# A two-layer graph network on one core: DVE operands moved from SBUF to PSUM, and a mask with them

## The chip, the cores and the metric

One core of a Trainium2 chip runs the whole program in one launch. The metric is the device time of that launch in microseconds (us), smaller is better. Engines are named as the profile names them: PE is the matrix engine, PEld its weight loads, DVE the vector engine, ACT the scalar engine, POOL the GpSimd engine, SP the engine that here only issues transfers. SBUF is the working memory of 128 partitions, PSUM the smaller memory (8 banks a partition) into which PE writes.

## What is computed

There are 50,000 nodes with 96 channels and 25,000 edges, sorted by destination. All is float32.

```
h = relu(layernorm(x));   x = x + layer0(h);   h = relu(layernorm(x));   x = x + layer1(h)
layer0: msg = relu(h[src] + edge_attr_96 @ We.T + be);  aggr = segment_sum(msg, dst)
        relu(((1+eps) h + aggr) @ W1.T + b1) @ W2.T + b2
layer1: node = BN(relu(h @ Wn + bn));  ef = BN(relu(edge_attr_4 @ We + be))
        m = BN(relu(concat(h[src], h[dst], ef) @ Wm + bm));  segment_sum(m, dst) + node
```

BN normalises over all rows (mean and variance of each channel), so the node features of layer 1 need a first pass that makes `u = relu(h @ Wn + bn)` with its sum and sum of squares, and a second one that adds the scaled `u` to `x`.

## The kernel before

The nodes lie in 98 groups of 512 rows (`G` = 4 tiles of 128 rows by 96 channels, so 128 x 384 elements a group), the edges in 49 groups of 512. `x` stays in SBUF all the time (`k.R`). There are four phases, with a barrier of all engines between them.

**edge_phase_0** (L186) runs 49 pipelined steps. A step of POOL issues 4 gathers of source rows (L331) and 4 scatter-adds of message sums to DRAM (L345), two and two in turn, each an indirect DMA; a pair of scatters waits until the pair before has landed (L343). DVE takes layer-norm statistics (L408, L410), compares destinations for the 0/1 matrices `S` that merge rows of one destination inside a pair of tiles (L419), and searches duplicates (L447): for each edge it counts the earlier edges with the same destination, by a compare of the destination row with the edge's own one, times a 0/1 mask `first` (128 x 2 x 256, in SBUF), summed into `earlier`. All of this stands on DVE in one written order.

**node_phase** (L538) is the MLP of layer 0 over 98 groups.

**edge_phase_1** (L794) runs `STEPS` = 53 steps t, unrolled in Python. Each step has parts of edge work and four slots `v`, and each slot, for t up to 24, holds one node group (98 slots in all): the u stage. Of the node work in a slot n:

- PE (`node`, L1159): 4 matmuls of group n-1 from `h1T` to `ps_u` (L1166, after the copy of group n-1 and the relu of group n-2), then 4 transposes of group n to `ps_hT[n % 2]` (L1174);
- ACT (`node`, L1078): copy of `ps_hT` to `h1T` (L1084), relu of `ps_u` to `u_sb` in SBUF (L1091), square of `u_sb` to `u_sq` in SBUF (L1095);
- DVE (`u_sums`, L980): two slots behind PE's transposes, it adds `u_sb` (L992) and `u_sq` (L998) to the running sums `u_sum`, all in SBUF;
- SP (`node`, L885): stores `u_sb` to DRAM and loads a later group of `h1`.

At t = 25 (`BN_AT`) the statistics are closed, and at t = 26 (`Y_AT`) the y stage begins, eight groups a step, two in each slot (`features`, L1010): DVE multiplies a group of u, loaded again by SP into the four buffers of `node_in`, in place by the scale row `a_row` (L1004, all SBUF), and adds it to `k.R` (L1008, all SBUF). The y stage takes 98 groups, so 13 steps.

The edge work of a step, beside the node slots: POOL gathers 8 x 128 rows of `h` (L936: source and destination rows, for t up to 48) and scatters 4 x 128 rows of sums of group t-4 (L790, for the first 34 groups; the other groups are held in SBUF and are scattered behind the gathers, in edge_phase_1 for three of them and in final_phase for the rest). A scatter pair waits for the pair before (L786) and for ACT's copy of the sums (L945); a gather waits until PE has transposed the rows that lay in its buffer four groups ago (L932). PE transposes the rows (L1148), multiplies (L1185 to L1187), transposes the message (L1208) and merges by `S` (L1155). DVE copies one PSUM tile (L1054), copies the message (L1062) with its statistics (L1063), and makes `S` by four compares of 128 x 256 elements (L1041, int32 row against a per-partition number, SBUF to SBUF). ACT copies and activates (L1104, L1111), and copies the sums (L1129), after the scatters of two groups before have landed (L1119).

**final_phase** (L1229) drains the held scatters on POOL, loads the sums block by block once all scatters into the block have landed, multiplies, and adds to `k.R` from PSUM (L1305), then stores.

The wait that the code prescribes for the slots of PE:

```
pe.wait_ge(hT_out, u + 1)
if u >= 1:
    pe.wait_ge(u_relu, u)
for j in range(G):
    last = T.matmul(ps_u[:, j, :], h1T[:, u % 2, j * P:(j + 1) * P], k.w_node[:, :], ...)
```

Of the kernel before, what the change touches and what calls it, by code (L numbers as in the profile page):

```python
# [33 lines left out]
ALU = mybir.AluOpType  # L34
# [6 lines left out]
G = 4  # L41
# [144 lines left out]
def edge_phase_0(nc, d, k):  # L186
    with Phase(nc, "e0") as ph:
# [35 lines left out]
        ps_ef = [ph.ps(f"ef{s}", [C, W]) for s in range(2)]  # L223

# [23 lines left out]
        with nc.Block() as block:  # L248
# [113 lines left out]
            def _(dve):  # L362
# [13 lines left out]
                dve.wait_ge(masks_made, 5)  # L376
                V.tensor_copy(dumpf[:, :], dumpi[:, :]).then_inc(rows_made, 1)
# [8 lines left out]
                def step(t):  # L386
# [53 lines left out]
                    if t.live(4):  # L440
# [3 lines left out]
                        for j in range(G):  # L444
# [3 lines left out]
                                                          first[:, j % 2, 0:n], ALU.is_equal, ALU.mult, accum_out=earlier[:, s, j:j + 1])  # L448
# [345 lines left out]
def edge_phase_1(nc, d, k):  # L794
    with Phase(nc, "e1") as ph:
# [15 lines left out]
        a_row = ph.sb("scale_row", [P, C])  # L811
# [9 lines left out]
        u_sq = k.hold[:, 5 * G * C:6 * G * C].rearrange("p (t c) -> p t c", c=C)  # L821
        h1T = k.hold[0:C1, 6 * G * C:6 * G * C + 2 * W].rearrange("p (v w) -> p v w", w=W)
        node_in = k.hold[:, NODE_IN:NODE_IN + 4 * G * C].rearrange("p (v t c) -> p v t c", t=G, c=C)
        assert 6 * G * C + 2 * W <= NODE_IN and NODE_IN + 4 * G * C <= HELD * G * C1
# [8 lines left out]
        ps_hT = [ph.ps(f"hT{s}", [P, W]) for s in range(2)]  # L833
        ps_u = ph.ps("u", [P, G, C])

# [11 lines left out]
        summed, stat, std_made, row_made, a_made = (ph.sem(n) for n in ("summed", "stat", "std_made", "row_made", "a_made"))  # L847
# [23 lines left out]
        with nc.Block() as block:  # L871

            @block.sync
            def _(sp):
# [77 lines left out]
            def _(dve):  # L952
# [15 lines left out]
                V.reduce_max(top[:, :], ps_hT[0][0:PAIRS, 0:P], AX.X).then_inc(need_dve, 1)  # L968
# [11 lines left out]
                def u_sums(t, v):  # L980
                    u = u_at(t, v, 2)
# [9 lines left out]
                    for r, ts in parts:  # L991
                        last = V.tensor_tensor(u_sum[0:r, 0, ts, :], u_sum[0:r, 0, ts, :], u_sb[0:r, u % 3, ts, :], ALU.add)  # L992
# [458 lines left out]
```

## Time and profile before

| | us |
|---|---|
| time, median of 3 runs (lowest to highest) | 2138.54 (2134.43 to 2140.14) |
| time of the profiled execution | 2141.41 |
| its span, first to last instruction | 2139.4 |
| POOL busy | 1529.6 (71%) |
| PE busy | 1415.7 (66%) |
| DVE busy | 1041.4 (49%) |
| ACT busy | 673.6 (31%) |

Where a row gives a count xN, its first number of us is the time from the first start to the last end, or the sum, as the heading of the view says. On DVE two instructions in a row overlap a little in the records, so a record of 0.55 us stands for a shorter step from start to start.

### The profile page before, as it was taken

The page shows a single profiled execution, that of the slowest core. Times are in us where ns is not written, and L with a number is a line of the kernel's source. Part 1 is how long each engine was busy: PE and PEld are TensorE (multiplying, and loading weights), DVE is VectorE, ACT ScalarE, POOL GpSimd, SP SyncE. Part 2 cuts the span into 40 slices and gives each one's busy share as a digit, 9 for nine tenths or more (in the row PEclk, how much of TensorE's full clock was granted, in tenths as well). Part 3 has the DMA queues.
Part 4 walks back from the last instruction along what each step waited for, and adds up shares of the span by engine and source line. Part 5 has one row for each costly group of instructions (what it writes and reads, how often), then busy time and mean ns, then how long its engine had stood idle before and what let it go on. Part 6 is the DMA issues. An engine that isn't in the chain of part 4 may idle for free. (4 is left out here: it accounts for less than half of the span.)

```text
span 2139.4 us, 30047 instructions
## 1 busy us (share of the span) xinstructions
PE 1415.7 (66%) x7082; PEld 1098.3 (51%) x7082; DVE 1041.4 (49%) x4072; ACT 673.6 (31%) x1524; POOL 1529.6 (71%) x1291
## 2 busy tenths in 40 slices
PE   1866666666665188778588787877534445775991
PEld 0655555555555055555467676765322223445991
DVE  3555555555554299999545333433534441322430
ACT  1222222222221078788555433432000001111440
POOL 4488888888885577767558788877888887764334
PEclk9999555555555599999789777776666666886995
DMA  8755554444543355555467665654544443325992
GB/s 310 244 109 108 108 108 108 108 108 108 109 108 54 62 187 192 196 196 198 136 171 190 139 143 137 146 140 95 134 116 102 110 112 64 82 59 148 314 281 35
DMA packets 211616, 298.28 MB, mean 139 GB/s; under 512 B 82980, under 2 KB 146084, under 8 KB 211528
## 3 DMA queue, kind: packets, MB, share of 16 engines
q1 hardware_dynamic: 129208, 229.62, 33.7%
q0 software_dynamic: 75264, 48.33, 17.1%
q10 hardware_dynamic: 7056, 19.27, 2.4%
q8 instruction: 41, 0.67, 0.1%
q14 instruction: 47, 0.39, 0.1%
HBM read 171.26 MB, written 125.84 MB: 139 GB/s over the span
## 5 line engine op out<-in xcount | busy, mean ns | idle before, releaser
L345 POOL DMA_INDIRECT agg<-e_tot,e_scatter_idx x196 | 315.6, 1610 | 113.2 <-issue 59.5
L790 POOL DMA_INDIRECT agg<-layer_tot,all_scatter_row x144 | 294.0, 2042 | 73.8 <-issue 42.2
L331 POOL DMA_INDIRECT e_xs<-in_x,e_gather_idx x196 | 219.7, 1121 | 75.9 <-issue 54.0
L514 PE MATMUL e_ps_pre<-layer_w_e,e_eaT 97*128 97x96 f32 x392 | 129.2, 433 | 206.2 <-ACT e_h L478 180.1
L936 POOL DMA_INDIRECT e_h_src<-h,all_src_row x196 | 210.8, 1075 | 59.9 <-issue 57.8
L936 POOL DMA_INDIRECT e_h_dst<-h,all_dst_row x196 | 193.8, 989 | 59.8 <-issue 52.1
L514 PEld LDWEIGHTS e_ps_pre<-layer_w_e,e_eaT 97*128 97x128 f32 x392 | 104.9, 328 | 220.2 <-ACT e_h L478 164.9
L531 PEld LDWEIGHTS e_ps_tot<-e_msg,e_same_dst 128*128 128x128 f32 x784 | 171.0, 330 | 75.8 <-issue 68.5
L1054 DVE COPY e_h_dstT<-e_ps_dT 96x512 f32<-96x512 f32 x49 | 33.6, 687 | 326.9 <-PE e_ps_dT L1148 326.9
L1166 PE MATMUL e_ps_u<-all_w_node,layer_hold 97*128 97x96 f32 x784 | 136.6, 331 | 76.9 <-ACT layer_hold L1091 76.2
L531 PE MATMUL e_ps_tot<-e_msg,e_same_dst 128*128 128x96 f32 x784 | 182.5, 427 | 3.9 <-DVE e_same_dst L419 3.9
L1166 PEld LDWEIGHTS e_ps_u<-all_w_node,layer_hold 97*128 97x128 f32 x784 | 125.5, 240 | 102.4 <-ACT layer_hold L1084 87.4
L745 PEld LDWEIGHTS n_ps_w<-layer_w,n_r1T 97*128 97x128 f32 x784 | 96.6, 193 | 132.8 <-ACT n_r1T L663 114.6
L1155 PE MATMUL e_ps_tot<-e_msg,e_same_dst 128*128 128x97 f32 x784 | 149.4, 362 | 22.4 <-issue 22.4
L1155 PEld LDWEIGHTS e_ps_tot<-e_msg,e_same_dst 128*128 128x128 f32 x784 | 142.3, 277 | 29.1 <-issue 28.9
L790 POOL DMA_INDIRECT agg<-layer_hold,all_scatter_row x52 | 80.9, 1556 | 105.3 <-DMA agg<-layer_hold,all_scatter_row 86.7
L428 DVE COPY e_scatter_idx<-all_scatter_row 128x4 int32 (+1 forms) x49 | 8.3, 170 | 291.4 <-DMA agg<-e_tot,e_scatter_idx 291.4
L745 PE MATMUL n_ps_w<-layer_w,n_r1T 97*128 97x96 f32 x784 | 111.2, 285 | 51.3 <-ACT n_r1T L663 51.3
L623 POOL TENSOR_TENSOR n_agg<-n_h,n_agg 128x384 f32<-128x384 f32 x98 | 98.2, 1002 | 61.2 <-DVE n_h L719 60.6
L1129 ACT COPY layer_tot<-e_ps_tot 128x388 f32<-128x388 f32 x36 | 17.3, 480 | 372.8 <-DMA agg<-layer_tot,all_scatter_row 363.4
L488 ACT ACTIVATE e_std<-e_var,all_ln_eps 128x12 f32<-128x12 f32 x49 | 14.9, 303 | 379.0 <-DVE e_var L439 379.0
L1148 PE MATMUL e_ps_sT<-all_ident,e_h_src 128*96 128x128 f32 x196 | 37.0, 321 | 132.7 <-DMA e_h_src<-h,all_src_row 132.7
(161 smaller groups left out, 3383.7 us busy)
## 6 DMA issues: line engine op xcount, KB each, us to landing
e_dst_row<-in_dst_row SPq DMA_DIRECT2D x98, 256.0 KB, 3.4
agg<-n_zero SPq DMA_DIRECT2D x49, 388.0 KB, 3.0
f_agg<-agg SPq DMA_DIRECT2D x49, 388.0 KB, 4.9
agg<-e_zero SPq DMA_DIRECT2D x32, 591.0 KB, 8.0
all_x<-in_x SPq DMA_DIRECT2D x49, 384.0 KB, 3.6
n_agg<-agg SPq DMA_DIRECT2D x98, 192.0 KB, 2.4
h<-n_h SPq DMA_DIRECT2D x98, 192.0 KB, 1.9
layer_hold<-h SPq DMA_DIRECT2D x98, 192.0 KB, 2.7
```

The costliest lines, as they stand in the source:

```text
L331: pool.indirect_dma_start(out=xs[:, s, j, :], out_offset=None, in_=xrows, in_offset=bass.IndirectOffsetOnAxis(ap=gidx[:, s, j:j + 1], axis ...
L345: pool.indirect_dma_start(out=aggrows, out_offset=bass.IndirectOffsetOnAxis(ap=sidx[:, t.slot(6), j:j + 1], axis=0), in_=tot[:, t.slot(6), ...
L514: T.matmul(ps_pre[s][:, j, :], eaT[:, s, j * P:(j + 1) * P], k.w_e0[:, :], start=True, stop=False)
L531: last = T.matmul(ps_tot[s][:, j, :], S[:, s, i, (j % 2) * P:(j % 2 + 1) * P], msg[:, s, i, :], start=(u == 0), stop=(u == 1))
L623: pool.tensor_tensor(agg[:, s, :, :], h0[:, t.slot(2), :, :], agg[:, s, :, :], ALU.add).then_inc(hh_made, 1)
L745: last = T.matmul(ps_2[s][:, j, :], r1T[:, s, j * P:(j + 1) * P], k.w2[:, :], start=True, stop=True)
L790: pool.indirect_dma_start(out=aggrows, out_offset=bass.IndirectOffsetOnAxis(ap=k.scatter_row[:, g * G + j:g * G + j + 1], axis=0), in_=tot ...
L936: pool.indirect_dma_start(out=to[:, s, j, :], out_offset=None, in_=hrows, in_offset=bass.IndirectOffsetOnAxis(ap=row[:, g * G + j:g * G + ...
L1054: V.tensor_copy(hdT[:, :], ps_d[:, :]).then_inc(dT_out, 1)
L1148: last = T.transpose(to[:, j * P:(j + 1) * P], of[:, s, j, :], k.ident[:, :])
L1155: last = T.matmul(ps_tot[:, j, :], S[:, s, i, (j % 2) * P:(j % 2 + 1) * P], msg[:, s, i, :], start=(u == 0), stop=(u == 1))
L1166: last = T.matmul(ps_u[:, j, :], h1T[:, u % 2, j * P:(j + 1) * P], k.w_node[:, :], start=True, stop=True)
```

## The change

In layer 1, no elementwise operation of DVE on the node features reads two operands in SBUF any more. The sum of u is taken from `ps_u` directly, with the relu as its first operation; the squares are written to PSUM by ACT; both sums run one slot behind PE instead of two. `u * a_row` goes to PSUM (two buffers, `ps_u` and the bank of the squares), with `a_row` itself in PSUM, where PE left it, so that its copy to SBUF goes; the add to `k.R` reads that PSUM buffer. To have the banks, `ps_hT` has one buffer in place of two. PE's matmuls of a slot wait for one thing more, DVE's sum of the group before (`u_added`); ACT's relu waits for one less. SP's load of a group of u waits for the multiplication of the group four before, not for its add. In layer 0 a copy of `first` to PSUM is made once, and L447 reads that. Nothing is changed in node_phase and final_phase, and L1041 and L419 stay as they are.

```diff
 # edge_phase_0
+        ps_first = ph.ps("first_mask", [P, 2, 2 * P])
...
                 dve.wait_ge(masks_made, 5)
+                V.tensor_copy(ps_first[:, :, :], first[:, :, :])
...
                             last = V.scalar_tensor_tensor(junk[:, j, 0:n], dr[:, s, at:at + n], k.dst_f[:, span(g * G + j, 1)],
-                                                          first[:, j % 2, 0:n], ALU.is_equal, ALU.mult, accum_out=earlier[:, s, j:j + 1])
+                                                          ps_first[:, j % 2, 0:n], ALU.is_equal, ALU.mult, accum_out=earlier[:, s, j:j + 1])
 # edge_phase_1
-        ps_hT = [ph.ps(f"hT{s}", [P, W]) for s in range(2)]
+        ps_hT = ph.ps("hT", [P, W])
         ps_u = ph.ps("u", [P, G, C])
+        ps_sq = ph.ps("u_squared", [P, G, C])
+        ps_y = (ps_u, ps_sq)
+        a_row = ps_hT[:, 0:C]
...
 # SP, u_load
-                        sp.wait_ge(y_made, y - 3)
+                        sp.wait_ge(y_scaled, y - 3)
...
 # DVE, u_sums
-                    u = u_at(t, v, 2)
+                    u = u_at(t, v, 1)
...
-                        last = V.tensor_tensor(u_sum[0:r, 0, ts, :], u_sum[0:r, 0, ts, :], u_sb[0:r, u % 3, ts, :], ALU.add)
+                        last = V.scalar_tensor_tensor(u_sum[0:r, 0, ts, :], ps_u[0:r, ts, :], 0.0, u_sum[0:r, 0, ts, :], ALU.max, ALU.add)
...
-                        last = V.tensor_tensor(u_sum[0:r, 1, ts, :], u_sum[0:r, 1, ts, :], u_sq[0:r, ts, :], ALU.add)
+                        last = V.tensor_tensor(u_sum[0:r, 1, ts, :], ps_sq[0:r, ts, :], u_sum[0:r, 1, ts, :], ALU.add)
...
                 def scale_u(y):
                     dve.wait_ge(u_in[y % 4], landed(y // 4))
-                    part = node_in[:, y % 4, :, :]
-                    V.tensor_tensor(part, part, a_row[:, :].rearrange("p (o c) -> p o c", o=1).broadcast_to([P, G, C]), ALU.mult).then_inc(y_scaled, 1)
+                    if y >= 2:
+                        dve.wait_ge(y_made, y - 1)
+                    V.tensor_tensor(ps_y[y % 2][:, :, :], node_in[:, y % 4, :, :],
+                                    a_row.rearrange("p (o c) -> p o c", o=1).broadcast_to([P, G, C]), ALU.mult).then_inc(y_scaled, 1)
...
-                    V.tensor_tensor(k.R[:, tiles(y), :], node_in[:, y % 4, :, :], k.R[:, tiles(y), :], ALU.add).then_inc(y_made, 1)
+                    V.tensor_tensor(k.R[:, tiles(y), :], ps_y[y % 2][:, :, :], k.R[:, tiles(y), :], ALU.add).then_inc(y_made, 1)
...
 # batch_norm
-                    V.tensor_copy(a_row[:, :], ps_hT[1][:, 0:C]).then_inc(a_made, 1)
-                    dve.wait_ge(a_made, 1)
...
 # ACT, node
-                        A.copy(h1T[0:C, u % 2, :], ps_hT[u % 2][0:C, :]).then_inc(hT_out, 1)
+                        A.copy(h1T[0:C, u % 2, :], ps_hT[0:C, :]).then_inc(hT_out, 1)
...
-                            act.wait_ge(u_added, u - 2)
...
-                        A.activation(u_sq, u_sb[:, u % 3, :, :], ACT.Square).then_inc(u_squared, 1)
+                        A.activation(ps_sq[:, :, :], u_sb[:, u % 3, :, :], ACT.Square).then_inc(u_squared, 1)
...
 # PE, node
                             pe.wait_ge(u_relu, u)
+                            pe.wait_ge(u_added, u)
...
-                        if u >= 2:
-                            pe.wait_ge(hT_out, u - 1)
+                        if u >= 1:
+                            pe.wait_ge(hT_out, u)
```

## Rows read from the trace of the kernel before

**Rows 1.** The page: busy time by engine.

```profile
PE 1415.7 (66%) x7082; PEld 1098.3 (51%) x7082; DVE 1041.4 (49%) x4072; ACT 673.6 (31%) x1524; POOL 1529.6 (71%) x1291
```

**Rows 2.** Timeline of POOL, y stage: start us, us, instruction [idle before].

```profile
1712.15 6.58 POOL L790 DMA_INDIRECT agg<-layer_tot,all_scatter_row  x1 [0.30 <-issue]
1719.03 1.57 POOL L790 DMA_INDIRECT agg<-layer_tot,all_scatter_row  x1 [0.30 <-issue]
...
1735.98 6.58 POOL L790 DMA_INDIRECT agg<-layer_tot,all_scatter_row  x1 [0.30 <-issue]
```

**Rows 3.** Timeline of DVE over the same microseconds.

```profile
1711.41 1.01 DVE L1008 TENSOR_TENSOR all_x<-layer_hold,all_x 128x384 f32<-128x384 f32 x2
1712.35 1.13 DVE L1041 TENSOR_SCALAR e_same_dst<-e_dst_row,all_dst_f 128x256 f32<-128x256 int32 x4
...
1716.21 1.01 DVE L1008 TENSOR_TENSOR all_x<-layer_hold,all_x 128x384 f32<-128x384 f32 x2
```

**Rows 4.** POOL's gathers (L936) by stretch: length, busy (count), clock, DMA share, GB/s.

```profile
1107.00:1492.50 385.50, 166.42 (x164) 0.80 0.61 144
1492.50:1777.60 285.10, 108.50 (x97) 0.64 0.46 110
1777.60:1897.80 120.20, 85.78 (x88) 0.78 0.32 79
```

**Rows 5.** POOL's scatters of line 790 by stretch, same columns.

```profile
1107.00:1492.50 385.50, 142.50 (x84) 0.80 0.61 144
1492.50:1777.60 285.10, 132.73 (x48) 0.64 0.46 110
...
1897.80:2140.00 242.20, 93.37 (x60) 0.79 0.63 176
```

**Rows 6.** Groups of DVE instructions by line: busy us, mean ns.

```profile
L1305 DVE TENSOR_TENSOR all_x<-f_ps_o,all_x 128x384 f32<-128x384 f32 x98 | 54.7, 558 | 132.6 <-PE f_ps_o L1349 132.6
...
L1008 DVE TENSOR_TENSOR all_x<-layer_hold,all_x 128x384 f32<-128x384 f32 x98 | 49.8, 547 | 0.0
```

**Rows 7.** Timeline, final phase: DVE's adds from PSUM beside a scatter.

```profile
2000.38 0.56 DVE L1305 TENSOR_TENSOR all_x<-f_ps_o,all_x 128x384 f32<-128x384 f32 x1 [0.75 <-PE f_ps_o L1349]
...
2000.69 1.55 POOL L790 DMA_INDIRECT agg<-layer_hold,all_scatter_row  x1 [4.39 <-DMA agg<-layer_hold,all_scatter_row]
```

**Rows 8.** Timeline, u stage: one turn of the slot loop.

```profile
1062.40 1.99 PE L1166 MATMUL e_ps_u<-all_w_node,layer_hold 97*128 97x96 f32 x8 [1.15 <-ACT layer_hold L1091]
...
1065.77 0.49 ACT L1091 ACTIVATE layer_hold<-e_ps_u 128x384 f32<-128x384 f32 x1
...
1066.29 0.56 DVE L992 TENSOR_TENSOR layer_hold<-layer_hold 128x384 f32<-128x384 f32 x1 [2.89 <-ACT layer_hold L1091]
...
1066.40 1.99 PE L1166 MATMUL e_ps_u<-all_w_node,layer_hold 97*128 97x96 f32 x8 [1.15 <-ACT layer_hold L1091]
```

**Rows 9.** Timeline: the same matmuls at 2.4 GHz, and POOL's long wait.

```profile
1089.41 1.10 PE L1166 MATMUL e_ps_u<-all_w_node,layer_hold 97*128 97x96 f32 x8 [1.15 <-ACT layer_hold L1091]
...
1092.11 1.10 PE L1166 MATMUL e_ps_u<-all_w_node,layer_hold 97*128 97x96 f32 x8 [1.15 <-ACT layer_hold L1091]
...
1107.82 1.62 POOL L790 DMA_INDIRECT agg<-layer_tot,all_scatter_row  x1 [14.45 <-ACT layer_tot L1129]
```

**Rows 10.** Timeline of ACT, u stage, later: its wait before the copy of sums.

```profile
1365.44 0.48 ACT L1129 COPY layer_tot<-e_ps_tot 128x388 f32<-128x388 f32 x1 [6.47 <-DMA agg<-layer_tot,all_scatter_row]
```

**Rows 11.** Timeline, layer 0: two gathers beside DVE's compares of line 419.

```profile
97.03 1.31 POOL L331 DMA_INDIRECT e_xs<-in_x,e_gather_idx  x1 [0.30 <-DMA agg<-e_tot,e_scatter_idx]
97.36 1.12 DVE L419 TENSOR_SCALAR e_same_dst<-e_dst_row,all_dst_f 128x256 f32<-128x256 int32 x4
...
407.10 1.78 POOL L331 DMA_INDIRECT e_xs<-in_x,e_gather_idx  x1 [0.30 <-DMA agg<-e_tot,e_scatter_idx]
407.17 1.12 DVE L419 TENSOR_SCALAR e_same_dst<-e_dst_row,all_dst_f 128x256 f32<-128x256 int32 x4
```

**Rows 12.** Timeline, layer 0: a long scatter.

```profile
186.11 1.85 POOL L345 DMA_INDIRECT agg<-e_tot,e_scatter_idx  x1 [0.30 <-issue]
```

More of the change, by code:

```diff
@@ L810, in edge_phase_1 @@
         a_col = ph.sb("scale_column", [C, P])
-        a_row = ph.sb("scale_row", [P, C])
         ones = ph.sb("ones", [P, 1])
@@ L820, in edge_phase_1 @@
         u_sum = k.hold[:, 3 * G * C:5 * G * C].rearrange("p (v t c) -> p v t c", t=G, c=C)
-        u_sq = k.hold[:, 5 * G * C:6 * G * C].rearrange("p (t c) -> p t c", c=C)
-        h1T = k.hold[0:C1, 6 * G * C:6 * G * C + 2 * W].rearrange("p (v w) -> p v w", w=W)
+        h1T = k.hold[0:C1, 5 * G * C:5 * G * C + 2 * W].rearrange("p (v w) -> p v w", w=W)
         node_in = k.hold[:, NODE_IN:NODE_IN + 4 * G * C].rearrange("p (v t c) -> p v t c", t=G, c=C)
-        assert 6 * G * C + 2 * W <= NODE_IN and NODE_IN + 4 * G * C <= HELD * G * C1
+        assert 5 * G * C + 2 * W <= NODE_IN and NODE_IN + 4 * G * C <= HELD * G * C1
         dst_kept = k.hold[:, 0:ET]
@@ L967, in _ @@
                 dve.wait_ge(need_pe, 1)
-                V.reduce_max(top[:, :], ps_hT[0][0:PAIRS, 0:P], AX.X).then_inc(need_dve, 1)
+                V.reduce_max(top[:, :], ps_hT[0:PAIRS, 0:P], AX.X).then_inc(need_dve, 1)
                 dve.wait_ge(need_dve, 3)
@@ L1019, in batch_norm @@
                     dve.wait_ge(summed, 1)
-                    V.tensor_scalar(mean[:, :], ps_hT[0][0:C, 0:2], 1.0 / NODES, None, ALU.mult).then_inc(stat, 1)
+                    V.tensor_scalar(mean[:, :], ps_u[0:C, 0, 0:2], 1.0 / NODES, None, ALU.mult).then_inc(stat, 1)
                     dve.wait_ge(stat, 1)
@@ L1137, in _ @@
                 pe.wait_ge(need_dve, 2)
-                T.transpose(ps_hT[0][0:PAIRS, 0:P], pair_max, k.ident[:, :]).then_inc(need_pe, 1)
+                T.transpose(ps_hT[0:PAIRS, 0:P], pair_max, k.ident[:, :]).then_inc(need_pe, 1)
                 pe.wait_ge(need_dve, 4)
@@ L1170, in node @@
                         pe.wait_ge(h1_in[u % 4], landed(u // 4))
-                        if u >= 2:
-                            pe.wait_ge(hT_out, u - 1)
+                        if u >= 1:
+                            pe.wait_ge(hT_out, u)
                         for j in range(G):
-                            last = T.transpose(ps_hT[u % 2][0:C, j * P:(j + 1) * P], node_in[:, u % 4, j, :], k.ident[:, :])
+                            last = T.transpose(ps_hT[0:C, j * P:(j + 1) * P], node_in[:, u % 4, j, :], k.ident[:, :])
                         last.then_inc(hT_made, 1)
@@ L1189, in _ @@
                         pe.wait_ge(stat, 6)
-                        T.matmul(ps_hT[1][:, 0:C], a_col[:, :], k.ident[0:C, 0:C], start=True, stop=True).then_inc(row_made, 1)
+                        T.matmul(a_row, a_col[:, :], k.ident[0:C, 0:C], start=True, stop=True).then_inc(row_made, 1)
                     node(t, 0)
@@ L1224, in _ @@
                             for j in range(G):
-                                last = T.matmul(ps_hT[0][0:C, v:v + 1], u_sum[:, v, j, :], ones[:, :], start=(j == 0), stop=(j == G - 1))
+                                last = T.matmul(ps_u[0:C, 0, v:v + 1], u_sum[:, v, j, :], ones[:, :], start=(j == 0), stop=(j == G - 1))
                         last.then_inc(summed, 1)
```

4 lines of the change are left out of this document (2 added, 2 removed).

## The prediction

> **What bounds the kernel now.** The shares of the page name no bound by themselves: POOL is busy 71% of the span, PE 66% [rows 1]. So I read POOL's timeline next. From the first gather of layer 1 at 1046 us to the last at 1906 us, nearly every indirect DMA starts 0.30 us after the end of the one before, and this 0.30 us is there even where nothing is waited for [rows 2]. POOL is a gapless line of descriptor writing; whatever shortens one of its instructions shortens the kernel, as long as no other engine becomes late. Behind the gathers comes the drain of the held scatters, one pair after another, a fixed row of work that only starts earlier.
>
> Next, the length of one POOL instruction. In the y stage every twelfth takes 6.58 us where its neighbour of the same line takes 1.57 us, and the steps come each 23.83 us (1712.15 to 1735.98) [rows 2]. DVE's timeline shows why: over just this time it runs an unbroken chain of tensor by tensor operations on SBUF operands, with the four compares of L1041 between them, which began before the scatter did and ends at 1717.2 [rows 3]. The scatter ends 1.5 us behind that, nearly its whole undisturbed length. POOL is held while such a chain runs.
>
> Is it the second SBUF operand that holds POOL, or any work of DVE? Two places tell. In final_phase DVE adds 128 x 384 elements from PSUM to SBUF 98 times [rows 6], beside scatters [rows 7], and the 60 scatters of that stretch mean 93.37 / 60 = 1.556 us [rows 5]: no hold at all. Between 1777.6 and 1897.8, where no u work is left, DVE still has L1041 and the copies from PSUM; 88 gathers mean 85.78 / 88 = 0.975 us [rows 4] against a floor of 0.94. So L1041 holds POOL a little, operations with one PSUM operand don't. The Trainium skill (SBUF — State Buffer, "SBUF: two separate sides") says that VectorE and GpSimd share a port pair, which an operation with two SBUF inputs or in a two-port mode takes for itself. The trace agrees as far as the 6.58 us go.
>
> **The sum.** The profiled execution took 2141.4 us, its span 2139.4; the median of the runs is 2138.5, so 2.9 us come off at the end.
>
> *y stage, 1492.5 to 1777.6.* 97 gathers and 48 scatters are busy 108.50 + 132.73 = 241.2 us [rows 4, 5]. With L1004 and L1008 off the second SBUF operand, what is left beside POOL is L1041, so a gather costs 0.975 us as in the stretch without u work, and a scatter 1.60 us, the mean of the first and the second of an undisturbed pair (1.62 and 1.57) [rows 9, 2]. 97 x 0.975 + 48 x 1.60 = 171.4. Gain 69.8 us, taken as **-70**; a step of 23.8 us becomes one of about 17.9. Bounds: no hold left at all (0.94 and 1.556) would give 241.2 - 165.9 = 75; L1041 holding in each of 12 steps for its whole 1.13 us [rows 3] would leave 75 - 14 = 61. I take the value nearest to the stretch that still has L1041. Late next would be DVE or the loads of u: per step DVE has 16 operations whose starts lie some 0.47 us apart, with L1041 and the copies about 11 us of 17.9, and SP's loads wait for less than before.
>
> *u stage from 1107 on, t = 5 to 24.* 164 gathers and 84 scatters are busy 166.42 + 142.50 = 308.9 us [rows 4, 5]; at 0.975 and 1.60 they would be 294.3. That is 14.6, and I take **-12**, since L1041 then meets scatters too, which 0.975 doesn't cover. Bounds 5 and 18.
>
> *The slot loop.* Here the change adds a wait. PE's matmuls of a slot now wait for DVE's sum of the group before, which itself waits for ACT's relu. At 1.2 GHz one turn takes 4.00 us (1062.40 to 1066.40): matmuls, transposes, copy, relu, and the matmuls start 0.14 us behind the relu [rows 8]. The add begins as the relu ends, and takes 0.56 us; so a turn grows by about 0.57, to 4.57, and at 2.4 GHz from 2.70 (1089.41 to 1092.11) to 3.27 [rows 8, 9]. The next square and the second sum lie beside it. That `ps_hT` has one buffer costs nothing: the matmuls ahead of the transposes in PE's own order have already waited for the same copy. What is queued behind: on PE the edge work of the step, on DVE the copies L1054 and L1062, now behind sums of a slot later; both have PE work beside them that is longer.
>
> Where does it reach POOL? At the start it does: POOL waits 14.45 us for the first sums (to 1107.82) [rows 9], so PE's chain of the first 16 slots sets the end there. Seven cold turns cost 4.0, of the other nine two are hidden behind the edge transposes and the message matmuls (0.3 and 0), the rest costs about 0.5 each: together **+7**. What POOL saves from holds before that point only lengthens its wait. Bounds: +5, and +9 if nothing is hidden. Later it doesn't: ACT arrives early at the copy of sums and sits up to 6.47 us there [rows 10] waiting for scatters, which is slack of the PE, ACT and DVE loop against POOL; three to four slots a step cost 1.5 to 2.3 of it, and POOL's own step shrinks by about 0.5.
>
> *Layer 0.* POOL is a gapless line here too. Of its scatters 13 are long, like the one of 1.85 us [rows 12], all beside the masked compares of L447: 13 x 0.25 = **-3**. The 37 long gathers stand beside L419 [rows 11], which the change leaves alone. Each L447 keeps its 128 or 256 elements; its price with a PSUM operand isn't in the trace, and the nearest rows are the adds of 128 x 384: 558 ns with a PSUM operand, 547 without [rows 6], so nothing to +11 ns; 0 is taken. The copy of the mask, some 0.6 us by the like of it (a record of 0.56 for 384 elements), lies in the start, where POOL later waits 24.7 us for the zeroing transfer: 0.
>
> *Other edits.* The copy of `a_row` goes, at a time when POOL runs on alone: 0. ACT's square writes PSUM; ACT isn't on the path. final_phase and node_phase: 0.
>
> Sum: -70 - 12 + 7 - 3 = **-78**. 2141.4 - 78 = 2063.4, less 2.9 = 2060.5, forecast **2061 us**.
>
> **Rivals.** (A) *It isn't the second operand.* Elementwise writes of DVE to SBUF hold POOL whatever they read; then the long instructions stay and only the loop's +7 shows: 2146 us. For it speaks that L1041, with one tensor operand, holds too; against it 98 adds beside scatters of 1.556 us. 4%.
>
> (B) *PE falls behind.* With longer gaps PE might stay at 1.2 GHz through the first steps, in which it now goes up (4.00 to 2.70 us a turn, rows 8 and 9). Eight turns of t = 2 and 3 at 1.30 more each cost 10, and some slack of later steps goes: 17 in all, 2078 us. 8%.
>
> (C) *The phase of layer 0 shifts.* DVE's order there is one chain from the masked compares to L419, and how long a gather is held hangs on where L419 starts: 0.07 us behind the gather's start gives 1.78 us, 0.33 us behind gives 1.31 [rows 11]. If each of the four masked compares is slower by some 0.06 us, the chain slips by 0.26, and of 37 long gathers some 32 shorten by 0.47: 15 us more gain, 2046 us. Slips to the other side are possible as well, and cost less than 10. 12%. 
> (D) *The loop closes through DVE's queue.* This one ends slower. DVE is in order, and the sum that PE waits for may stand behind the second sum, which waits for ACT's square, and a PSUM copy: a turn of 4.00 + 0.56 + 0.56 + 0.69 = 5.8 us (the 0.69 being the duration of L1054's copy), four to a step 23, with the edge matmuls about 27 us a step against POOL's 18. Over 20 steps that is 180 us, less the 78: 2240 us. It decides from where a step of PE takes 22 us, for then 20 steps lose what the rest gains. In the rows the copies of DVE wait for PE and not PE for them, so I give it 3%.
>
> **Chances and range.** The forecast 73%, with 2050 to 2078 as its own range from the bounds (y stage 61 to 75, u stage 5 to 18, loop 5 to 9, layer 0 0 to 5); A 4%, B 8%, C 12%, D 3%. The range takes in B and C: 2040 to 2085. About 0.3% (6 us) is what a measurement of this kernel can tell from no change. Faster by more: the forecast, B and C, 93%. A lies at that edge: half of it counts as same, half as slower, with D 5% slower, 2% same.
>
> **What would show it.** In the changed profile: scatters of L790 in the y stage at 1.6 us with none over 3; steps of the y stage near 18 us; gathers of the u stage near 0.97; POOL's first wait for L1129's copy 5 to 8 us longer; slot turns of 4.57 and 3.27; no new wait of POOL past that; long gathers beside L419 unchanged in number. Long scatters left beside L1004 and L1008 would prove A; POOL waiting for ACT in the u stage would prove B or D; gathers of L331 at 1.3 in place of 1.78 would prove C.

## The result, and the profile after

The changed kernel takes 2068.19 us (median of 4 runs, 2064.46 to 2072.43), the kernel before 2137.11 (4 runs, 2134.43 to 2140.14) beside it: a ratio of 0.968, 95% interval 0.965 to 0.970. The profiled spans are 2066.9 and 2139.4 us, 72.5 apart, where the prediction summed up 78 and its time was 2061.

To see where the 72.5 us lie I cut both traces at POOL's first gather of a step, since the same gather stands at each cut. Beside the length of each stretch stands POOL's **hold**, what its indirect DMAs take over an undisturbed one (where they take more; 0.96 us for a gather of layer 1, 1.58 for a scatter; 0.98 and 1.577 in layer 0), and its **wait**, idle time between two of them above the 0.30 us that is always there. All are sums over rows of POOL's timeline.

| stretch | before | after | hold before, after | wait before, after |
|---|---|---|---|---|
| layer 0, steps 8 to 48 | 539.9 | 539.5 | 33.3, 33.0 | 1.5, 1.5 |
| layer 1, t = 0 to 4 (first slots) | 75.5 | 87.4 | 3.6, 0.3 | 14.4, 29.8 |
| t = 5 to 24 (u stage) | 370.7 | 357.9 | 18.5, 6.0 | 1.3, 1.1 |
| t = 25 to 36 (y stage) | 285.0 | 217.2 | 73.9, 6.1 | 0.7, 0.7 |
| t = 37 to 47 | 120.3 | 118.9 | 2.6, 1.3 | 0.4, 0.4 |

The first gather of layer 1 comes 1.0 us earlier, and 1.4 us are won behind the last step. So -1.0 + 11.9 - 12.8 - 67.9 - 1.4 - 1.4 = -72.6.

The page after, against [rows 1] (busy us by engine; then groups by line: busy, mean ns, and the idle time before them with what ended it). POOL is busy 86 us less, which is more than the gain, and the last two rows hold the price: L995 now ends the waits of PE's matmuls.

```profile
PE 1429.2 (69%) x7082; PEld 1108.0 (54%) x7082; DVE 1037.9 (50%) x4072; ACT 675.2 (33%) x1524; POOL 1443.6 (70%) x1291
...
L792 POOL DMA_INDIRECT agg<-layer_tot,all_scatter_row x144 | 233.6, 1622 | 82.2 <-issue 42.4
...
L1169 PE MATMUL e_ps_u<-all_w_node,layer_hold 97*128 97x96 f32 x784 | 134.1, 326 | 71.7 <-DVE layer_hold L995 70.9
...
L995 DVE SCALAR_TENSOR_TENSOR layer_hold<-e_ps_u,layer_hold 128x384 f32<-128x384 f32 (+1 forms) x99 | 54.6, 553 | 252.9 <-ACT layer_hold L1093 252.9
```

The gathers of layer 1 by stretch (length, busy with count, clock, DMA share, GB/s), against [rows 4]: 93.35 / 97 = 0.962 us in the y stage, where it was 1.119.

```profile
1132.70:1490.60 357.90, 156.32 (x160) 0.81 0.62 150
1490.60:1707.80 217.20, 93.35 (x97) 0.64 0.61 145
1707.80:1826.70 118.90, 84.50 (x88) 0.75 0.33 79
```

The timeline of a y step (start us, us, instruction), against [rows 2, 3]. The same chain of multiplications, adds and compares runs on DVE, and the scatters beside it take 1.6 us and not 6.58. What is left in the whole stretch is five scatters of 2.16 to 2.28 us, like the one in the next step; the four compares of L1044 begin while each of them runs.

```profile
1640.32 1.65 POOL L792 DMA_INDIRECT agg<-layer_tot,all_scatter_row  x1 [0.30 <-issue]
1640.61 0.55 DVE L1013 TENSOR_TENSOR all_x<-e_ps_u,all_x 128x384 f32<-128x384 f32 x1
...
1641.54 1.13 DVE L1044 TENSOR_SCALAR e_same_dst<-e_dst_row,all_dst_f 128x256 f32<-128x256 int32 x4
1642.27 1.60 POOL L792 DMA_INDIRECT agg<-layer_tot,all_scatter_row  x1 [0.30 <-issue]
...
1658.18 2.16 POOL L792 DMA_INDIRECT agg<-layer_tot,all_scatter_row  x1 [0.30 <-issue]
...
1659.39 1.13 DVE L1044 TENSOR_SCALAR e_same_dst<-e_dst_row,all_dst_f 128x256 f32<-128x256 int32 x4
```

The slot loop, against [rows 8, 9], at the start and later. A turn at 1.2 GHz takes 4.60 us (1062.60 to 1067.20) for 4.00, and PE names L995, the first sum. At 2.4 GHz it takes 3.29 (1090.16 to 1093.45) for 2.70. But the turn after the next one is slow again: the eight matmuls take 2.00 us at 1096.74, and not 1.10. POOL waits twice: 5.70 us before a gather, whose row names no releaser (by the code it is where POOL waits for PE's transposes of the rows in its buffer), and 24.50 for the sums.

```profile
1062.60 2.00 PE L1169 MATMUL e_ps_u<-all_w_node,layer_hold 97*128 97x96 f32 x8 [1.74 <-DVE layer_hold L995]
...
1066.49 0.56 DVE L995 SCALAR_TENSOR_TENSOR layer_hold<-e_ps_u,layer_hold 128x384 f32<-128x384 f32 x1 [3.51 <-ACT layer_hold L1093]
...
1067.20 2.00 PE L1169 MATMUL e_ps_u<-all_w_node,layer_hold 97*128 97x96 f32 x8 [1.74 <-DVE layer_hold L995]
...
1090.16 1.10 PE L1169 MATMUL e_ps_u<-all_w_node,layer_hold 97*128 97x96 f32 x8 [0.48 <-DVE layer_hold L995]
1090.83 0.94 POOL L939 DMA_INDIRECT e_h_src<-h,all_src_row  x1 [5.70 <-issue]
...
1093.45 1.10 PE L1169 MATMUL e_ps_u<-all_w_node,layer_hold 97*128 97x96 f32 x8 [1.75 <-DVE layer_hold L995]
...
1096.74 2.00 PE L1169 MATMUL e_ps_u<-all_w_node,layer_hold 97*128 97x96 f32 x8 [1.74 <-DVE layer_hold L995]
...
1120.02 1.62 POOL L792 DMA_INDIRECT agg<-layer_tot,all_scatter_row  x1 [24.50 <-ACT layer_tot L1131]
```

The windows of all engines over 1084 to 1108 us (length; busy of PE, PEld, DVE, ACT, POOL; granted clock; DMA share; GB/s), first before, then after: the granted clock is 0.94 and then 0.75.

```profile
1084.00:1108.00 24.00, 20.31 (x136) 16.63 (x136) 13.12 (x28) 13.86 (x28) 7.41 (x9) 0.94 0.60 177
```

```profile
1084.00:1108.00 24.00, 17.59 (x92) 13.85 (x93) 8.74 (x18) 10.27 (x21) 4.73 (x5) 0.75 0.45 139
```

From the first to the 16th copy of ACT (L1087) it is 51.9 us before and 64.9 after. The turns, from copy to copy, in us:

```
before 3.55 4.00x7           3.01 2.69 2.69 3.88 2.69 2.69 2.69
after  3.55 4.67 4.59x6      3.29 3.29 4.59 5.52 3.29 4.59 4.59
```

Of the 13.0 us more, seven turns at the start hold 4.2, three later ones 0.3, 0.6 and 0.6 (the wait alone), and 1.9, 1.6, 1.9 and 1.9 stand at turns that were at 2.4 GHz before and are at 1.2 now.

### The profile page after: what moved, and what is told of

Its sections match the earlier page's. It is cut to its first block and busy times, and to the rows that moved or that the text cites. A ratio compares the mean times of both kernels' runs of the same rounds, so it can differ in the third digit from the quotient of the medians.

```text
span 2066.9 us, 30144 instructions
## 1 busy us (share of the span) xinstructions
PE 1429.2 (69%) x7082; PEld 1108.0 (54%) x7082; DVE 1037.9 (50%) x4072; ACT 675.2 (33%) x1524; POOL 1443.6 (70%) x1291
## 5 line engine op out<-in xcount | busy, mean ns | idle before, releaser
L792 POOL DMA_INDIRECT agg<-layer_tot,all_scatter_row x144 | 233.6, 1622 | 82.2 <-issue 42.4
L939 POOL DMA_INDIRECT e_h_src<-h,all_src_row x196 | 190.9, 974 | 65.3 <-issue 62.6
L939 POOL DMA_INDIRECT e_h_dst<-h,all_dst_row x196 | 188.9, 964 | 59.7 <-issue 55.5
L533 PEld LDWEIGHTS e_ps_tot<-e_msg,e_same_dst 128*128 128x128 f32 x784 | 171.0, 331 | 76.0 <-issue 70.1
L1157 PE MATMUL e_ps_tot<-e_msg,e_same_dst 128*128 128x97 f32 x784 | 165.8, 391 | 23.1 <-issue 23.1
L995 DVE SCALAR_TENSOR_TENSOR layer_hold<-e_ps_u,layer_hold 128x384 f32<-128x384 f32 (+1 forms) x99 | 54.6, 553 | 252.9 <-ACT layer_hold L1093 252.9
L1157 PEld LDWEIGHTS e_ps_tot<-e_msg,e_same_dst 128*128 128x128 f32 x784 | 156.9, 302 | 29.4 <-issue 29.1
L517 PE MATMUL e_ps_pre<-e_h,all_ident 128*128 128x96 f32 x392 | 124.4, 421 | 0.0
```

Of the source, the lines that this page charges most:

```text
L517: last = T.matmul(ps_pre[s][:, j, :], k.ident[:, :], h[:, s, j, :], start=False, stop=True)
L533: last = T.matmul(ps_tot[s][:, j, :], S[:, s, i, (j % 2) * P:(j % 2 + 1) * P], msg[:, s, i, :], start=(u == 0), stop=(u == 1))
L792: pool.indirect_dma_start(out=aggrows, out_offset=bass.IndirectOffsetOnAxis(ap=k.scatter_row[:, g * G + j:g * G + j + 1], axis=0), in_=tot ...
L939: pool.indirect_dma_start(out=to[:, s, j, :], out_offset=None, in_=hrows, in_offset=bass.IndirectOffsetOnAxis(ap=row[:, g * G + j:g * G + ...
L995: last = V.scalar_tensor_tensor(u_sum[0:r, 0, ts, :], ps_u[0:r, ts, :], 0.0, u_sum[0:r, 0, ts, :], ALU.max, ALU.add)
L1157: last = T.matmul(ps_tot[:, j, :], S[:, s, i, (j % 2) * P:(j % 2 + 1) * P], msg[:, s, i, :], start=(u == 0), stop=(u == 1))
```

## The experiments

They ask four things. Which part of the change brings what (the first three)? Is the slot loop's loss the new wait (the next three)? Does the second operand hold POOL, or the place of the result? And what holds POOL where the change left it held? Where the text says hold or wait, the definitions above apply. The kernel before ran beside them all: its median was 2144.76 us beside the first four, 2132.6 beside the opened loop, the running sums, the two operands and the destination row, and 2131.7 beside the last three. Ratios are to these.

**Layer 0 alone.** Before, with the mask in PSUM.

```diff
+        ps_first = ph.ps("first_mask", [P, 2, 2 * P])
+                V.tensor_copy(ps_first[:, :, :], first[:, :, :])
-    first[:, j % 2, 0:n], ALU.is_equal, ...
+    ps_first[:, j % 2, 0:n], ALU.is_equal, ...
```

> The change of layer 0 alone (mask in PSUM, layer 1 as before). My theory, that POOL is held by DVE's compares of line 419 and only for a quarter of a microsecond by some of the masked compares: the 13 long scatters go, the held gathers stay, 1 to 3 us faster, no verdict. Rival, that the masked compares with their second SBUF operand carry much of the hold of layer 0: over 8 us faster.

Measured: 2140.29 us, 0.9975 (0.9959 to 0.9992). The steps 8 to 48 of layer 0 take 539.6 us for 539.9, with 32.7 us of hold for 33.3. The ratio's interval allows 2 to 9 us, the stretches show a few tenths: the rest lies in places where this kernel is the same as before (t = 5 to 24, 3.5 us longer; the way to layer 1's first gather, 2.1 shorter), so that part is spread between executions. The edit does what was expected of it: of the 13 scatters longer than 1.65 us in the kernel before, one is left, and the held gathers stay. The scatter of [rows 12] takes 1.62 us in the changed kernel, with the same masked compares beside it, now on `ps_first`:

```profile
185.08 1.62 POOL L346 DMA_INDIRECT agg<-e_tot,e_scatter_idx  x1 [0.30 <-issue]
```

The two traces alone do not size this. Over steps 8 to 48 the three traces with the mask in SBUF (before, the y stage alone, the wait alone) take 539.9, 542.2 and 541.2 us, with 13, 10 and 13 such scatters in layer 0. The eight with it in PSUM (this one, the changed kernel twice, the slots alone, the opened loop, the running sums, the two operands, the one without compares) take 538.3 to 539.6, with one or none. The means are 541.1 and 539.1: the mask is worth about 2 us, an estimate from these eleven traces.

**The y stage alone.** Before, with the multiplication into PSUM, `a_row` left there, and the add from there.

```diff
-                    part = node_in[:, y % 4, :, :]
-                    V.tensor_tensor(part, part, a_row[:, :]..., ALU.mult)
+                    V.tensor_tensor(ps_y[y % 2][:, :, :], node_in[:, y % 4, :, :], a_row..., ALU.mult)
...
-                    V.tensor_tensor(k.R[:, tiles(y), :], node_in[:, y % 4, :, :], k.R[:, tiles(y), :], ALU.add)
+                    V.tensor_tensor(k.R[:, tiles(y), :], ps_y[y % 2][:, :, :], k.R[:, tiles(y), :], ALU.add)
```

> The y stage alone through PSUM, u stage and layer 0 as before. My theory (the sum of three separate parts): steps of the y stage go from 23.8 to 18.0 us, POOL's wait for the first sums stays near 14 us, the whole is 66 to 70 us faster, as fast as the whole change. Rival, that the y stage can only be as quick behind a quick u stage: less than 55 us.

Measured: 2076.06 us, 0.9677 (0.9642 to 0.9713), the whole change's ratio. t = 25 to 36 take 218.0 us for 285.0; the first slots stay at 76.1, the u stage at 371.4. So the y stage carries it all.

**The slots alone.** The changed kernel with the y stage of before (the edit above, turned round). The mask of layer 0 stays in PSUM, although the expectation says that layer 0 is as before.

> The u stage alone as in the change (sums from PSUM, squares in PSUM, PE waits for the sum), y stage and layer 0 as before. My theory: POOL's steps of the u stage go to 17.85 us (13 us gained over 20 steps), the start loses 12 us, so within 3 us of the kernel before. Rival, that the u stage gains more than it costs: 8 us or more faster.

Measured: 2139.51 us, 0.9971 (0.9954 to 0.9988). First slots 87.5 us (wait 29.9), u stage 358.0 (hold 6.1), y stage 285.1. Plus 12.0 and minus 12.7: the slot part of the change pays back just what it costs. The ratio says 6 us faster, 3 to 10 by its interval; slots and mask come to about 3 in the stretches.

**The wait alone.** Before, with its operands in SBUF, but the sums one slot behind PE and the new wait. No operand moves.

```diff
-                    u = u_at(t, v, 2)
+                    u = u_at(t, v, 1)
...
                             pe.wait_ge(u_relu, u)
+                            pe.wait_ge(u_added, u)
```

> The kernel before with only the new wait: DVE sums one slot behind PE, PE's matmuls wait for the sum; all operands stay in SBUF. My theory: slot turns of 4.59 and 3.29 us as in the changed kernel, the clock of PE falls back to 1.2 GHz within the steps, POOL's first sums come 12 us later, and the holds stay, so 10 to 16 us slower than before. Rival, that the late start of the changed kernel comes from the single PSUM buffer of the transposes or from operands in PSUM: turns stay at 4.00 and 2.70, no change.

Measured: 2151.05 us, 1.0027 (1.0007 to 1.0048). First slots 90.2 us for 75.5, wait 30.8; u stage 367.5, 3.2 less than before. Its timeline has the turn of the changed kernel, 4.59 us from copy to copy, with the matmuls' wait of 1.74 us on the sum, here L992 with both operands in SBUF:

```profile
1066.79 0.58 ACT L1084 COPY layer_hold<-e_ps_hT 96x512 f32<-96x512 f32 x1 [3.07 <-PE e_ps_hT L1175]
...
1068.50 2.00 PE L1167 MATMUL e_ps_u<-all_w_node,layer_hold 97*128 97x96 f32 x8 [1.74 <-DVE layer_hold L992]
...
1071.38 0.58 ACT L1084 COPY layer_hold<-e_ps_hT 96x512 f32<-96x512 f32 x1 [3.07 <-PE e_ps_hT L1175]
```

The time lost was expected at 10 to 16 us and is about 6, since the sums one slot earlier also hold POOL less: in the u stage 15.2 us and not 18.5, in the first slots 1.9 and not 3.6. At the start, where 14.7 us are lost, it is the order of the slot that costs them, not where an operand lies.

**The loop opened.** The changed kernel with two buffers of `ps_u`, for which the squares go back to SBUF; PE waits for the sum of the group before the last.

```diff
-                        if u >= 1:
-                            pe.wait_ge(u_relu, u)
-                            pe.wait_ge(u_added, u)
+                        if u >= 2:
+                            pe.wait_ge(u_relu, u - 1)
+                            pe.wait_ge(u_added, u - 1)
```

> The changed kernel with two PSUM buffers for u and none for the squares: PE's matmuls wait for relu and sum of two groups before, and the second sum reads two SBUF operands again. My theory, that the start was lost to the closed loop: slot turns fall to 3.5 us at 1.2 GHz, POOL's wait for the first sums falls from 29 us to under 12, the start is 18 to 22 us quicker than in the changed kernel; the second sum holds POOL for part of the 12 us. In all 8 to 16 us faster than the changed kernel, 2052 to 2060 on a chip where that takes 2068. Rival, that the start is bound by the clock and the edge work: start no quicker than 5 us.

Measured: 2056.96 us, 0.9641 (0.9612 to 0.9671). First slots 74.0 us for 87.4, wait 15.7. A turn at the start takes 3.55 us, and PE waits for ACT's copy in place of the sum; later it is 2.24, with the matmuls at 1.13:

```profile
1064.05 0.58 ACT L1087 COPY layer_hold<-e_ps_hT 96x512 f32<-96x512 f32 x1 [2.02 <-PE e_ps_hT L1177]
...
1064.69 2.02 PE L1169 MATMUL e_ps_u<-all_w_node,layer_hold 97*128 97x96 f32 x8 [0.67 <-ACT layer_hold L1087]
...
1067.60 0.58 ACT L1087 COPY layer_hold<-e_ps_hT 96x512 f32<-96x512 f32 x1 [2.02 <-PE e_ps_hT L1177]
...
1096.89 1.13 PE L1169 MATMUL e_ps_u<-all_w_node,layer_hold 97*128 97x96 f32 x8 [0.34 <-ACT layer_hold L1087]
...
1103.64 1.62 POOL L792 DMA_INDIRECT agg<-layer_tot,all_scatter_row  x1 [15.81 <-ACT layer_tot L1131]
```

The expectation was met in the turns, and missed in the size: the first slots gain 13.4 us on the changed kernel, not 18 to 22, and POOL still waits 15.7 us, not under 12. Four later turns, among those with edge work of PE, take 4.06, 3.38, 6.10 and 2.96 us, and the first 16 copies take 51.6 us in all, no less than the 51.9 of the kernel before. The second sum reads two SBUF operands again, and the u stage gets 5.4 us longer (hold 11.3 for 6.0).

**The running sums in PSUM.** The changed kernel with PE's old wait: both sums are kept in PSUM, 128 x 192 elements each, so that a group is added in two halves (195 adds each in place of 97).

```diff
-     V.scalar_tensor_tensor(u_sum[0:r, 0, ts, :], ps_u[0:r, ts, :], 0.0, u_sum[0:r, 0, ts, :], ALU.max, ALU.add)
+     V.tensor_tensor(ps_acc[0:r, 0, 0:n, :], u_sb[0:r, u % 3, ts, :], ps_acc[0:r, 0, 0:n, :], ALU.add)
...
-                            pe.wait_ge(u_added, u)
```

> The changed kernel with the running sums themselves in one PSUM bank (two tiles by two folded on one another, four short operations a group in place of two), u and its squares read from SBUF, two slots behind PE as before the change, and without the new wait of PE. My theory: turns of 4.00 and 2.70 us, POOL's wait 14 us, u stage without holds but for line 1041: 10 to 13 us faster than the changed kernel, about 2056. Rival, that reading and writing the same PSUM bank is slow or that four short operations delay DVE's copies: no gain.

Measured: 2061.57 us, 0.9656 (0.9627 to 0.9684). Turns as before (4.00 and 2.69), first slots 74.4 us, wait 16.4; but the u stage takes 365.0, hold 13.2. No sum has a second SBUF operand here, and still POOL is held more than in the changed kernel. Of its 240 indirect DMAs in the u stage 13 are longer than undisturbed ones by over 0.1 us, and all 13 run beside compares of L1047; in the changed kernel two are. The expected gain of 10 to 13 us on the changed kernel was missed by this; why the compares hold POOL more often here was not settled.

**Two operands in SBUF, the result in PSUM.** The changed kernel with `a_row` copied to SBUF as before.

```diff
-        a_row = ps_hT[:, 0:C]
+        a_row = ph.sb("scale_row", [P, C])
+                    V.tensor_copy(a_row[:, :], ps_hT[:, 0:C]).then_inc(a_made, 1)
```

> The changed kernel, but the scale row lies in SBUF again: the multiplication of the y stage reads two SBUF operands and writes PSUM, the add reads PSUM and SBUF. My theory, that the second SBUF operand that is read holds POOL: indirect DMAs of the y stage are held again, by the pairs of multiplications (up to 1 us each, 12 to 35 us in all), but not for 5 us. Rival, that the write of a result to SBUF is what holds: y stage as quick as in the changed kernel or quicker, 218 us for its twelve steps. Second rival, any operand in PSUM frees POOL: the same 218.

Measured: 2083.38 us (one run). t = 25 to 36 take 229.7 us for 217.2, hold 18.5 for 6.1. Of the rest of the span, layer 1 begins 3.8 us earlier and what lies behind t = 47 is 3.4 longer, so the stretch tells more here than the time of the one run. Its timeline of the y stage has long scatters where two multiplications run, and these write only PSUM:

```profile
1647.15 0.54 DVE L1008 TENSOR_TENSOR e_ps_u<-layer_hold,e_scale_row 128x384 f32<-128x384 f32 x1
1647.61 0.56 DVE L1008 TENSOR_TENSOR e_ps_u_squared<-layer_hold,e_scale_row 128x384 f32<-128x384 f32 x1
1647.66 2.56 POOL L792 DMA_INDIRECT agg<-layer_tot,all_scatter_row  x1 [0.30 <-issue]
...
1650.53 0.55 DVE L1008 TENSOR_TENSOR e_ps_u_squared<-layer_hold,e_scale_row 128x384 f32<-128x384 f32 x1
1650.53 2.01 POOL L792 DMA_INDIRECT agg<-layer_tot,all_scatter_row  x1 [0.30 <-issue]
```

Four compares begin while the first of these two scatters runs, none beside the second. Of the 36 indirect DMAs of the stretch that are held by over 0.1 us, 26 run beside multiplications and no compare; in the changed kernel five are held that long, all beside compares.

So a result in PSUM does not free POOL when both operands are read from SBUF. That the price is 12.5 us and not the 67.9 of both lines may be read from the same rows, though no run shows it by itself: the multiplications stand in pairs, with a pair of adds from PSUM behind each, so no chain of two-operand work is longer than one pair.

**The compares of layer 0 on PSUM.** The changed kernel, in which ACT copies each step's destination row to PSUM as float32; the compares of L421 and the masked ones read it there (the mask is back in SBUF).

```diff
+                        A.copy(ps_dr[:, :], dr[:, s, :]).then_inc(drp_made, 1)
-     pair = dr[:, s, (j // 2) * 2 * P:(j // 2 + 1) * 2 * P]
+     pair = ps_dr[:, (j // 2) * 2 * P:(j // 2 + 1) * 2 * P]
```

> The changed kernel, but in layer 0 ACT copies each destination row to PSUM as float32, and both the compares of line 419 and the masked compares read it there; the mask is in SBUF again. My theory, that the compares of line 419 with their SBUF row are what holds POOL's gathers in layer 0: all gathers of layer 0 take 0.95 to 1.02 us, its steps fall from 13.5 to 12.65 us, 30 to 38 us faster than the changed kernel. Rival, that the gathers are long because of the statistics (lines 408 and 410) or the transfers: gathers of 1.78 us stay, no gain.

Measured: 2042.49 us, 0.9581 (0.9554 to 0.9608). Steps 8 to 48 of layer 0 take 514.3 us for 539.5, hold 7.4 for 33.0. A gather beside the compares, in the changed kernel and then here:

```profile
405.88 1.12 DVE L421 TENSOR_SCALAR e_same_dst<-e_dst_row,all_dst_f 128x256 f32<-128x256 int32 x4
...
405.98 1.61 POOL L332 DMA_INDIRECT e_xs<-in_x,e_gather_idx  x1 [0.30 <-DMA agg<-e_tot,e_scatter_idx]
```

```profile
391.65 1.64 DVE L421 TENSOR_SCALAR e_same_dst<-e_ps_dst_row,all_dst_f 128x256 f32<-128x256 f32 x4
391.75 0.98 POOL L333 DMA_INDIRECT e_xs<-in_x,e_gather_idx  x1 [0.30 <-DMA agg<-e_tot,e_scatter_idx]
```

With the same 0.10 us between the starts the gather takes 0.98 and not 1.61. So these compares, with one tensor operand, hold POOL when they read it as int32 from SBUF, and don't when they read it as float32 from PSUM. The edit moved place and type together, and no run has a float32 row in SBUF, so it isn't shown which of the two frees POOL. That they are slower by themselves (1.64 us for four, not 1.12) costs nothing that the stretch shows. The expectation, 30 to 38 us faster than the changed kernel, was too high: a step takes 12.86 us, not 12.65, and by the ratios it is some 21 us, as the first slots are 2.6 us longer.

**Both.** The opened loop and the destination row in PSUM.

> The two quickest parts together: PE's loop of the u stage open (two buffers for u) and the destination row of layer 0 in PSUM. If the parts lie one behind the other on POOL's line and don't touch each other, as I hold: 8 us less than e_dst_row_in_psum for the start and the u stage, about 0.954 of the kernel before, 2034 us where that takes 2133. Rival, that a quicker layer 0 or u stage uncovers another bound: no more than 3 us beyond e_dst_row_in_psum.

Measured: 2027.48 us, 0.9497 (0.9461 to 0.9534), the fastest of the study, 37.6 us below the changed kernel beside it (2065.10, the last run below). Layer 0 is 25.3 us shorter than in the changed kernel's first trace, the first slots 17.5 (wait 11.2), the u stage 6.1 longer (hold 12.0). The ratio is 0.0084 below that of the destination row alone, some 18 us where 8 were expected; the later turns of the first slots are shorter here than in the opened loop alone (3.88 us for its longest of 6.10), which stays unexplained.

**Without the compares of layer 1.** The opened loop with `S` of layer 1 set to ones once, and one compare of 4 elements in place of four of 256. It leaves out the merging of rows with one destination, so its sums of layer 1 are not the reference's.

```diff
+                V.memset(S[:, :, :, :], 1.0).then_inc(ones_made, 1)
...
-     V.tensor_scalar(S[:, g % 2, j, :], pair, k.dst_f[...], None, ALU.is_equal)
+     if j == 3:
+         V.tensor_scalar(S[:, g % 2, j, 0:4], pair[:, 0:4], k.dst_f[...], None, ALU.is_equal)
```

> e_loop_open with the compares of line 1041 of layer 1 left out but for four elements a step (the matrices S of layer 1 hold ones, so sums of layer 1 are not the reference's). It tells how much of what still holds POOL in the u stage (11 us over 20 steps) is the compares' and how much the second sum's with its two SBUF operands. My theory, that the compares hold whenever they fall together with an indirect DMA, and lengthen the second sum's chain: 11 falls to 4 to 6, and in the y stage 6 falls to under 1. Rival, that the second sum alone makes the 11: it stays over 9.

Measured: 2056.65 us (one run), 0.3 from the opened loop. The u stage keeps 11.5 us of hold, the y stage falls from 6.4 to 3.0. My own theory, that the compares hold POOL in the u stage, fell, and the rival stands, that the second sum with its two SBUF operands does: all 20 indirect DMAs that are held by over 0.1 us run beside it. Its part is rather 5 us than all 11, as the changed kernel keeps 6.0 us in this stage with only two instructions held that long. A scatter beside it, with no compare near:

```profile
1307.06 0.56 DVE L1002 TENSOR_TENSOR layer_hold<-layer_hold 128x384 f32<-128x384 f32 x1
1307.20 1.87 POOL L792 DMA_INDIRECT agg<-layer_tot,all_scatter_row  x1 [0.31 <-issue]
```

**The changed kernel again**, beside the last two.

> The changed kernel once more, on the chip of its neighbours, as what they are compared with: 0.968 of the kernel before, within 0.004; POOL's wait for the first sums 29 to 32 us. Of its start, my theory is that 5 of the 12 us lost come from turns at 1.2 GHz; so turns of 4.59 us should again stand between those of 3.29 us. Rival, that this was a chance of one execution: the turns at t = 2 and 3 are then all 3.29 us and the wait is under 26 us.

Measured: 2065.10 us, 0.9673 (0.9636 to 0.9710). First slots 87.5 us, u stage 357.9, y stage 216.5, and the turns at 1.2 and 2.4 GHz alternate as in the first trace (3.29, 3.29, 4.59, 5.57, 3.28, 4.59, 4.59). So, as expected, the clock's part of the loss is no accident of one execution.

## Why the prediction was right, and where it missed

**The main reason held.** POOL was a gapless line of descriptor writing, held by DVE's operations with two SBUF operands, and freeing it is the gain. The y stage was forecast at -70 and gave -67.9; its step went from 23.8 to 17.86 (1640.32 to 1658.18), near the forecast 17.9. The u stage was forecast at -12 and gave -12.8. Rival A, that the place of what DVE reads doesn't matter, is refuted by the scatters of 1.6 us in the same chain, and the experiment with two SBUF operands shows that the result's place doesn't save it. The Trainium skill (SBUF — State Buffer, "SBUF: two separate sides") names two conditions under which a DVE instruction takes the port pair that it shares with GpSimd: two SBUF inputs, or a two-port mode. The first it limits to a GpSimd instruction that reads SBUF, and it infers that a `tensor_tensor` leaves the writing of descriptors alone. Here the measurement decides: scatters beside a `tensor_tensor` with two SBUF operands and no compare took 2.01 us (its result in PSUM) and 1.87 (in SBUF), undisturbed ones 1.58. The compares with one tensor operand held gathers for 1.61 us in place of 0.98; whether they ran in a two-port mode no run shows.

**The slot loop is the step that missed.** The prediction took +7, with 9 as its upper bound, though its own terms (4.0, 0.3, 0 and seven of 0.5) add up to 7.8; +11.9 was measured, with 15.4 us more of waiting against 3.3 less of hold. The mechanism was right: 0.59 us more a turn (4.59 and 3.29, forecast 4.57 and 3.27), and the loop with the wait alone loses 14.7 us at the start with the same turns. The size wasn't, for a reason that the prediction held to be a rival: B, PE back at 1.2 GHz. I had it for the eight turns of t = 2 and 3, and priced it at 10 us on top of the 7; it came in four of them. The lengthened turns of 3.29 us leave PE idle 1.75 us before each group's matmuls, where it was 1.15 [rows 9], and the granted clock of 1084 to 1108 us falls from 0.94 to 0.75. By the list of turns above, the wait alone has 14 turns of mostly 0.6, about 8 us, which is what the terms add up to, and the clock the other 5 (four turns at some 1.3, an estimate from the list). It is the new wait that brings these slow turns: from the ninth turn on all six traces with it have some of 4.59 us (the changed kernel twice, the slots alone, the wait alone, the two operands, the destination row), and the four without it that keep one buffer of `ps_u` (before, the layer 0 edit, the y stage alone, the running sums) have none. What the clock alone costs shows in the kernel with layer 0's destination row in PSUM: its slots are those of the changed kernel, but two more of its turns, the ninth and tenth, stay at 1.2 GHz (4.59 and 4.60 in place of 3.29), and its first slots take 90.0 us for 87.4, which is 2 x 1.30. Forecast and rival weren't exclusive, and I had treated them so.

**Later steps.** PE's step of four turns is 17.06 us in the u stage (from one copy of sums to the next, 1119.26 to 1136.32) against POOL's 17.85: POOL hides it, as the prediction said, with no new wait (1.1 us in all), but with 0.8 us left of the slack that was seen as 6.47 us [rows 10]. Rival D, the loop closed through DVE's queue, did not come.

**Layer 0.** I took -3, from 13 long scatters beside the masked compares. The mechanism held: the long scatters are gone in the changed kernel. The size is about -2 by the eleven traces above, though the two traces of before and after are only 0.4 us apart, for there the hold of the scatters falls by 2.5 us (6.6 to 4.1) and that of the gathers rises by 2.1 (26.7 to 28.8). Much the greater hold was that of the compares of L419, which the change leaves, and which the prediction had rightly seen beside the 37 long gathers; the row in PSUM took 25.6 of 33.0 us of hold away. Rival C, a shift of DVE's phase, came to the other side and gained nothing. The compares start ahead of the gather that they hold in 3 of 38 cases before and in 19 of 44 after (0.10 us ahead in one step, 405.88 to 405.98, where it was 0.07 behind in the same step before [rows 11]). The long gathers became more, 43 for 37, and shorter, 11 near 1.8 us for 25, with the sum of their holds about the same; in the other traces with the mask in SBUF it is 28.5 and 30.4 us, so no price of the shift is shown. The sign of being wrong that the prediction named, another number of long gathers, was there. Its cause, masked compares slower by 65 ns, was not: they take 477 ns for 487 at 128 x 256.

**The sum.** 4.9 of the loop, 2.1 of the y stage and 2.0 of layer 0 and the way to layer 1 missing, 0.8 of the u stage and 2.8 of the tail and the end more: 5.4 us, which is the span's 72.5 against 78. The medians lie 68.9 apart, as the profiled execution after was 0.7 us above its median, and the one of before 4.3 above the median of its four runs.

## What to carry to other kernels

Where POOL issues indirect DMAs without a gap, count each operation of DVE by what it reads: of two tensor operands one in PSUM was enough to free POOL here, a result in PSUM was not, and what is held longest stands beside unbroken chains. A single-buffered PSUM tile that PE writes and DVE must now also read is a closed loop: add all its links by their rows, ask what clock PE will be granted at the longer turn, and spend a bank on a second buffer if there is one. And put the parts of a change apart: here the slots' gain and loss cancel, and the best kernel keeps the y stage, opens the loop, and moves the row of compares that the change had left alone.

## What the hardware showed that I had not expected

- A compare against a per-partition number, one tensor operand of 128 x 256 int32 in SBUF, holds an indirect DMA that runs beside it (1.61 us for 0.98), and four of them in a row do it in only 1.12 us. Read as float32 from PSUM they don't hold.
- Reading float32 from PSUM and not int32 from SBUF costs such a compare much (470 ns for 341), while one operand in PSUM costs an operation with two tensor operands next to nothing: L995 and L1001 558 ns against 555 and 556, L449 342 against 346 for 128 elements. The groups by line, first of the changed kernel, then of the one with the destination row in PSUM:

```profile
L421 DVE TENSOR_SCALAR e_same_dst<-e_dst_row,all_dst_f 128x256 f32<-128x256 int32 x196 | 54.9, 341 | 0.0
```

```profile
L421 DVE TENSOR_SCALAR e_same_dst<-e_ps_dst_row,all_dst_f 128x256 f32<-128x256 f32 x196 | 80.4, 470 | 6.7 <-ACT e_ps_dst_row L476 6.7
```

- PE's granted clock followed small changes in the slot's gaps: with 0.6 us more in each turn it alternated between its two levels, 1.2 and 2.4 GHz, where before it had stayed up from the ninth turn to the sixteenth. With the wait alone it stayed down longer than in the changed kernel (nine of 4.59 us in a row, where the changed kernel had six), and the long wait grew to 26.78 us.
